# Mamba stage of a two-layer cross-attention network: new places for the scaling of the next row, for the exponentials and for one convolution, and input weights split in column parts

### What is the reference?

```python
zxbcdt = _rms(x, norm_w) @ in_proj_w              # 512 x 2320
z, xBC = zxbcdt[..., :1024], zxbcdt[..., 1024:2304]
dt = softplus(zxbcdt[..., -16:] + dt_bias)
xBC = silu(conv_b + causal 4-tap convolution of xBC)
xh, Bm, Cm = xBC[..., :1024], xBC[..., 1024:1152], xBC[..., 1152:]
decay = exp(dt * -exp(A_log)); dbx = dt[..., None] * xh
def step(h, (dec, u, bt, ct)):
    h = h * dec + u[..., None] * bt
    return h, einsum('bhpn,bn->bhp', h, ct)
y = scan(step) + D_skip * xh
out = x + _rms(y * silu(z), gnorm_w) @ out_proj_w
```

### What was edited?

ACT scales the next row's y two quarters at a time at the ends of slots 6 and 7, after the x and z of these slots, and no longer in slots 4 to 7 ahead of them. At a row's start the decay exponential is taken before C's Silu, so that it comes right after the exponential and logarithm of slot 8, and both Silus follow it. DVE convolves B before it joins and carries the older tiles. The input weights are split in three column parts (C, B and dt; then X; then Z), the first before y is scaled, the others between the first row's steps; the first identity is loaded ahead of y, with a semaphore of its own. The output weights are split at the ends of slots 0 to 3. Two buffers change places between shared and own memory.

```diff
--- before.py
+++ after.py
@@ -679,15 +679,16 @@
 
         raw = shared[:, 0:KT * (DC + HM)].rearrange("p (k n) -> p k n", k=KT)
         nw = shared[:, KT * (DC + HM):KT * (DC + HM) + KT]
-        small_loaded, eyes_loaded = s.dma("small_loaded", 5), s.dma("eyes_loaded", TQ)
+        small_loaded, eyes_loaded = s.dma("small_loaded", 5), [s.dma(f"eyes{c}_loaded") for c in range(TQ)]
         dtb_loaded, am_loaded = s.dma("dtb_loaded"), s.dma("am_loaded")
-        wi_high, wi_low, am_exp, am_ready = s.one("wi_high"), s.one("wi_low"), s.one("am_exp"), s.one("am_ready")
+        PARTS = (slice(BC, DC + HM), slice(XC, BC), slice(ZC, XC))
+        wi_high, wi_low, am_exp, am_ready = s.one("wi_high", KT), s.one("wi_low", KT), s.one("am_exp"), s.one("am_ready")
         y, ri = sb("y", [P, TQ, D]), sb("ri", [P, TQ])
         yt = [sb(f"y{h}", [P, KT, S], F32R) for h in "hl"]
-        cv, xs, sz = part(2, S), part(3, S), part(3, S)
+        cv, xs, sz = sb("cv", [P, 2, S]), part(3, S), part(3, S)
         gm, cp = part(GR, 2, S), part(2, 2, LATE)
         xp, xw, hs = sb("xp", [P, 2, TQ, P]), sb("xw", [P, TQ - 1, P]), sb("hs", [P, TQ - 1, P])
-        u, sq, ssq = part(2, S), sb("sq", [P, S]), sb("ssq", [P, 2, S])
+        u, sq, ssq = part(2, S), sb("sq", [P, S]), part(2, S)
         us = [sb(f"us{h}", [P, 2, S], F32R) for h in "hl"]
         bk, ct, g = sb("bk", [P, TQ, P]), sb("ct", [P, S]), sb("g", [P, S])
         v, ex, ul = sb("v", [HM, S]), sb("ex", [HM, S]), sb("ul", [HM, S])
@@ -740,7 +741,7 @@
                 def project(b, bank, column, width, summed):
                     w.wait_ge(yt_low, b * TQ + TQ - 1)
                     for k in range(KT):
-                        w.wait_ge(wi_low, k)
+                        w.wait_ge(wi_low, 0 if column >= BC else 1 if column >= XC else 2, k)
                         done = mm3(e, ps[0:width, bank, :], [w_[:, k, column:column + width] for w_ in wi], [y_[:, k, :] for y_ in yt], k == 0, k == KT - 1)
                     done.then_inc(summed.sem, 1)
 
@@ -810,7 +811,7 @@
                         done.then_inc(o_step.sem, 1)
 
                 def turn_y(b, q):
-                    w.wait_ge(eyes_loaded)
+                    w.wait_ge(eyes_loaded[0])
                     w.wait_ge(y_scaled, b * TQ + q)
                     if q >= 2:
                         w.wait_ge(yt_low, b * TQ + q - 2)
@@ -949,23 +950,19 @@
                 for j in range(2):
                     e.dma_start(skip[j * 64:(j + 1) * 64, :], a["skip"].rearrange("(m j) -> j m", j=2)[j:j + 1, :].broadcast_to([64, MI]),
                                 allow_slow_non_contiguous=True).then_inc(small_loaded.sem, 16)
-                for k in range(KT):
-                    e.activation(wi[0][:, k, :], raw[:, k, :], ACT.Copy, scale=nw[:, k:k + 1]).then_inc(wi_high.sem, 1)
-                    if k == 1:
-                        for q in range(TQ):
-                            scale_y(0, q)
-                w.wait_ge(am_loaded)
-                e.activation(am[:], am[:], ACT.Exp).then_inc(am_exp.sem, 1)
-                w.wait_ge(small_loaded)
+                def split_weights(n):
+                    for k in range(KT):
+                        e.activation(wi[0][:, k, PARTS[n]], raw[:, k, PARTS[n]], ACT.Copy, scale=nw[:, k:k + 1]).then_inc(wi_high.sem, 1)
+
+                split_weights(0)
+                for q in range(TQ):
+                    scale_y(0, q)
                 for t in SLOTS:
-                    for m in range(2 * t, min(2 * t + 2, MI)) if t >= 0 else ():
-                        w.wait_ge(wo_loaded[m % TQ], m // TQ)
-                        e.activation(wo[0][:, m, :], y[:, m % TQ, :], ACT.Copy, scale=gw[:, m:m + 1]).then_inc(wo_high.sem, 1)
                     for b in batch_at(t, 0):
-                        finish_cb(b, 0)
                         w.wait_ge(dt_ready, b)
                         w.wait_ge(am_ready)
                         e.activation(ex[:], v[:], ACT.Exp, scale=am[:, 0:1]).then_inc(decay.sem, 1)
+                        finish_cb(b, 0)
                         finish_cb(b, 1)
                     for b in batch_at(t, 1):
                         w.wait_ge(small_turned, b)
@@ -996,12 +993,23 @@
                     for b in made_ready(t):
                         for q in range(TQ):
                             split_y(b, q)
+                        if t < 0:
+                            split_weights(1)
+                            w.wait_ge(small_loaded)
                         tap_cb(b, 0)
+                        if t < 0:
+                            split_weights(2)
+                            w.wait_ge(am_loaded)
+                            e.activation(am[:], am[:], ACT.Exp).then_inc(am_exp.sem, 1)
                     for b, m in tile_of(t):
-                        if m >= TQ and b + 1 < rows:
-                            scale_y(b + 1, m - TQ)
                         finish_x(b, m)
                         finish_z(b, m)
+                        if m >= MI - 2 and b + 1 < rows:
+                            for q in range(2 * (m - MI + 2), 2 * (m - MI + 2) + 2):
+                                scale_y(b + 1, q)
+                    for m in range(2 * t, min(2 * t + 2, MI)) if t >= 0 else ():
+                        w.wait_ge(wo_loaded[m % TQ], m // TQ)
+                        e.activation(wo[0][:, m, :], y[:, m % TQ, :], ACT.Copy, scale=gw[:, m:m + 1]).then_inc(wo_high.sem, 1)
                     for b in made_ready(t):
                         w.wait_ge(dt_negated, b)
                         e.preload_act_table_set("natural_log_exp_and_others")
@@ -1075,31 +1083,27 @@
 
                 e.memset(ones[:], 1.0)
                 e.memset(d1[:], 0.0)
-                for k in range(KT):
-                    w.wait_ge(wi_high, k)
-                    e.scalar_tensor_tensor(out=wi[1][:, k, :], in0=raw[:, k, :], scalar=nw[:, k:k + 1],
-                                           in1=wi[0][:, k, :].bitcast(F32), op0=ALU.mult, op1=ALU.subtract).then_inc(wi_low.sem, 1)
-                w.wait_ge(am_exp)
-                e.tensor_scalar(am[:], am[:], -1.0, None, ALU.mult).then_inc(am_ready.sem, 1)
-                for loaded in (small_loaded, eyes_loaded, dtb_loaded):
-                    w.wait_ge(loaded)
+                def split_weights(n):
+                    for k in range(KT):
+                        w.wait_ge(wi_high, n, k)
+                        e.scalar_tensor_tensor(out=wi[1][:, k, PARTS[n]], in0=raw[:, k, PARTS[n]], scalar=nw[:, k:k + 1],
+                                               in1=wi[0][:, k, PARTS[n]].bitcast(F32), op0=ALU.mult, op1=ALU.subtract).then_inc(wi_low.sem, 1)
+
+                split_weights(0)
 
                 for t in SLOTS:
-                    for m in range(2 * t, min(2 * t + 2, MI)) if t >= 0 else ():
-                        w.wait_ge(wo_high, m)
-                        e.scalar_tensor_tensor(out=wo[1][:, m, :], in0=y[:, m % TQ, :], scalar=gw[:, m:m + 1], in1=wo[0][:, m, :].bitcast(F32),
-                                               op0=ALU.mult, op1=ALU.subtract).then_inc(wo_low.sem, 1)
                     for b in batch_at(t, 0):
                         w.wait_ge(dt_log, b)
                         e.tensor_tensor(ul[:], ul[:], ex[:], ALU.subtract).then_inc(dt_fixed.sem, 1)
                         w.wait_ge(dt_fixed, b)
                         e.scalar_tensor_tensor(out=v[:], in0=v[:], scalar=0.0, in1=ul[:], op0=ALU.max, op1=ALU.add).then_inc(dt_ready.sem, 1)
+                    for b in batch_at(t, 0):
+                        convolve(b, 3, ZX, (BC - XC) // P, 1, cb_tap, b, 1, cb_conv)
                     for b, m in tile_of(t - 3):
                         join(b, m)
                     for b, m in tile_of(t - 2):
                         carry(b, m)
                     for b in batch_at(t, 0):
-                        convolve(b, 3, ZX, (BC - XC) // P, 1, cb_tap, b, 1, cb_conv)
                         w.wait_ge(decay, b)
                         e.tensor_copy(d1[:, starts], ex[:, starts]).then_inc(starts_kept.sem, 1)
                         w.wait_ge(starts_kept, b)
@@ -1126,6 +1130,10 @@
                     for b in made_ready(t):
                         split_y(b, 2)
                         split_y(b, 3)
+                        if t < 0:
+                            split_weights(1)
+                            for loaded in (small_loaded, *eyes_loaded, dtb_loaded):
+                                w.wait_ge(loaded)
                         convolve(b, 0, X, (CC - XC) // P, 0, cb_tap, b, 0, cb_conv)
                         w.wait_ge(dt_summed, b)
                         w.wait_ge(small_turned, b - 1)
@@ -1140,8 +1148,16 @@
                         e.tensor_scalar(ul[:], ex[:], 1.0, None, ALU.add).then_inc(dt_grown.sem, 1)
                         w.wait_ge(dt_grown, b)
```

(13 more changed lines are left out.)

### What does the profiler show before the change?

One profiled execution on the slowest core, in us unless ns is written; L12 is line 12 of the kernel. 1 busy time (PEld: TensorE's weight loads), 2 busy tenths in 40 slices (PEclk: granted clock), 3 DMA queues, 4 the chain that ended last, 5 costly groups with the idle time before them and its releaser, 6 DMA issues. The chain is left out here.

```text
span 3402.0 us, 49826 instructions
## 1 busy us (share of the span) xinstructions
PE 3063.2 (90%) x18376; PEld 2297.3 (68%) x18376; DVE 2196.5 (65%) x3545; ACT 1545.6 (45%) x3273; POOL 1722.4 (51%) x1605
## 2 busy tenths in 40 slices
PE   8879999983889989898998989999998958999998
PEld 7745555552777777676777777777777746777775
DVE  2168989973767667666666766666676656666643
ACT  1156777764333334333333333333333247666663
POOL 0037999983655655575566556556665701111110
PEclk9989999996999999999999999999999979999999
DMA  4322333332321232222123222222322263454423
GB/s 126 111 85 89 107 102 104 108 123 55 107 91 56 84 97 72 74 93 89 55 84 97 79 79 84 87 64 76 105 72 77 72 194 120 140 170 151 132 88 98
DMA packets 212274, 331.55 MB, mean 97 GB/s; under 512 B 67504, under 2 KB 100912, under 8 KB 211520
## 3 DMA queue, kind: packets, MB, share of 16 engines
q1 hardware_dynamic: 207008, 327.55, 30.5%
q10 hardware_dynamic: 5024, 0.81, 0.1%
HBM read 249.98 MB, written 78.32 MB: 96 GB/s over the span
## 5 line engine op out<-in xcount | busy, mean ns | idle before, releaser
L93 PE MATMUL mb_ps<-mb_yh,mb_wih 128*128 128x512 f32 (+1 forms) x1216 | 516.4, 425 | 40.8 <-DVE shared L1024 37.2
L94 PE MATMUL mb_ps<-mb_yl,mb_wih 128*128 128x512 f32 (+1 forms) x1216 | 499.1, 410 | 0.0
L95 PE MATMUL mb_ps<-mb_yh,mb_wil 128*128 128x512 f32 (+1 forms) x1216 | 497.2, 409 | 0.0
L1024 DVE SCALAR_TENSOR_TENSOR shared<-mb_ps,mb_cw,shared 128x511 f32<-128x511 f32 (+2 forms) x480 | 357.5, 745 | 148.1 <-ACT shared L904 75.5
L1162 POOL TENSOR_TENSOR mb_xw<-mb_xp,shared 128x192 f32<-128x192 f32 x256 | 214.5, 854 | 436.4 <-DVE shared L1062 383.6
L1591 POOL TENSOR_TENSOR l_sc<-l_sc,l_rs 128x616 f32<-128x616 f32 x64 | 77.9, 1217 | 515.5 <-DVE l_rs L1569 515.5
L1169 POOL TENSOR_TENSOR shared<-shared,mb_g 128x512 f32<-128x512 f32 x256 | 325.1, 1290 | 7.5 <-ACT mb_g L987 7.5
L93 PEld LDWEIGHTS mb_ps<-mb_yh,mb_wih 128*128 128x128 f32 (+1 forms) x1216 | 234.9, 193 | 108.2 <-DVE shared L1024 44.2
L1154 POOL TENSOR_TENSOR shared<-shared 128x512 f32<-128x512 f32 x128 | 164.5, 1285 | 281.3 <-DVE shared L1033 281.3
L1062 DVE TENSOR_TENSOR_SCAN shared<-shared,mb_eyes 128x512 f32<-128x512 f32 x256 | 303.4, 1221 | 0.1
L1175 POOL TENSOR_TENSOR shared<-mb_ct,shared 128x384 f32<-128x384 f32 x256 | 292.2, 1162 | 0.0
(11 more groups left out here) (212 smaller groups left out, 7223.4 us busy)
## 6 DMA issues: line engine op xcount, KB each, us to landing
shared<-scratch_decay SPq DMA_DIRECT2D x128, 512.0 KB, 5.2
shared<-scratch_prefix SPq DMA_DIRECT2D x128, 384.0 KB, 4.1
l_x_in<-in_xT SPq DMA_DIRECT2D x64, 256.0 KB, 2.7
l_xb<-in_x SPq DMA_DIRECT2D x64, 256.0 KB, 3.1
scratch_y<-l_y SPq DMA_DIRECT2D x64, 256.0 KB, 3.5
mb_y<-scratch_y SPq DMA_DIRECT2D x64, 256.0 KB, 4.5
scratch_o<-mb_y SPq DMA_DIRECT2D x64, 256.0 KB, 4.7
l_o_in<-scratch_o SPq DMA_DIRECT2D x64, 256.0 KB, 5.8
```

The costliest lines, as they stand in the source:

```text
L93: e.matmul(out, w[0], x[0], start=start, stop=False)
L94: e.matmul(out, w[0], x[1], start=False, stop=False)
L95: return e.matmul(out, w[1], x[0], start=False, stop=stop)
L1024: e.scalar_tensor_tensor(out=cv[:, ring, n:S], in0=ps[:, bank, 0:S - n], scalar=cw[:, j, k:k + 1], in1=cv[:, ring, n:S], op0=ALU.mult, op1 ...
```

### How long did it take before?

| | before |
|---|---|
| time, median of 3 (lowest to highest) | 3402.19 us (3401.5 to 3407.31) |
| profiled execution: time, span | 3403.82 us, 3402.0 us |
| PE busy, share of the span | 3063.2 us, 90% |
| DVE busy | 2196.5 us, 65% |
| ACT busy | 1545.6 us, 45% |
| POOL busy | 1722.4 us, 51% |
| mean granted TensorE clock | 0.953 of full speed |
| one row's length in the middle (1810 to 1927 us): PE busy | 107.01 of 117.00 us |

### Faster or slower?

New time over old: 0.9615, so faster.

The changed kernel takes 3273.92 us (median of 4, 3271.28 to 3278.24) against 3402.24 us before (3401.50 to 3407.31): a ratio of 0.9615, 95% interval 0.9604 to 0.9626, 128 us less. The profiled execution has a span of 3270.3 us against 3402.0 us.

What follows compares the result with a forecast made beforehand. The prediction took the Mamba stage to be bound by TensorE, with a few waits every row. Its terms, 94 + 22 + 15 + 5 = 136 us off 3402, gave 3266 us, between 3245 and 3295.

Steps and rivals of the forecast that it cites:

- Bound by TensorE, with slot 4's wait as the largest loss: Mamba stage: TensorE's slots follow without gaps except a few waits every row; the largest, in slot 4, is for y's load.
- 94 us of idle time ahead of the turn of x, from slot 4's wait: Slot 4, 15 rows: TensorE loses 97.0 us before turning x; scaling y two slots later removes 94 us.
- 22 us of clock, from the slot behind the wait: Slot after slot 4's wait: 12.83 us turn to turn against 11.37 us next, 1.46 us a row, 22 us in 15 rows.
- 15 us at the row boundary, from convolving B first and two table loads less: Row boundary: most of TensorE's 2.06 us wait for B's convolution goes, half returns; gain 1 us a row, 15 us.
- the expectation that only half of the wait would return: Row boundary: half of the removed wait was to return as a wait for the first x and z.
- 5 us at the start, from weights in parts and the first identity ahead: Stage start: TensorE begins some 8 us sooner, but two split parts stand between the first row's steps; net 5 us.
- The sum of 136 us: Whole kernel: 94 + 22 + 15 + 5 = 136 us off 3402 us, giving 3266 us.
- The way to the other side that was named: Slot 7's scaling delays y's turn and the late join delays rows' first slots, beyond slot 4's 8 us: 3415 us; slower 0.02.

### Why was the prediction right, and where its terms were not?

The main cause of the 128 us is one wait. In slot 4 of 15 rows ACT stood about 12 us for the load of the next row's y, ahead of the activations that TensorE's next transpose needs; TensorE stood 5.6 to 7.5 us for them and then ran at a granted clock of 0.50 for some 3 to 6 us. With the scalings moved two slots later and nothing else changed, the kernel took 3273.24 us against 3406.86 us; with them put back in the changed kernel, 3411.81 us against 3405.27 us. The wait came from the load's late issue together with the early place of its first use, and either one mended is enough: with the load issued ahead of tile 4's decay and prefix rows, and the scalings untouched, the kernel took 3271.29 us. The scalings' number, and their place ahead of x and z, cost nothing measurable by themselves.

Of the points of the prediction:

- *Bound by TensorE, with slot 4's wait as the largest loss.* Right. The turns of tiles 5, 6 and 7 follow each other every 11.36 us in both kernels, and without the wait so do those of tiles 4 and 5.
- *94 us of idle time ahead of the turn of x, from slot 4's wait.* Right for the long waits: all 15, together 94.7 us, went (of the 18 waits counted there two were short ones of 1 us and one of 0.2 us, not three of 1 us). But TensorE's waits ahead of the turn of x fell from 97.0 us only to 11.5 us with the scaling alone, by 85.5 us, and the stage's idle time by 83.9 us. Short waits of 1.05 us stand at 11 row boundaries in place of 2, just those where the clock stays high: at the others the slow clock hides them, since TensorE takes 6.8 us from z's projection to that turn and not 5.3 us.
- *22 us of clock, from the slot behind the wait.* Mis-sized: busy time in the stage fell by 46.1 us with the scaling alone. First, the 22 us were read from one row, 12.83 us from the turn behind the wait to the next, and that row is one of the shorter: in the 15 rows it is 12.65 to 14.13 us, 13.47 us in the mean, against 11.36 us. That makes 31.7 us. Second, the same low level stood at 13 of 15 row boundaries too, some 60 us after slot 4's wait, and with that wait gone it stood at 4, although the boundary's own stall of 2.06 us had not changed. Nine slow stretches of 1.45 us less are 13 us of busy time; but as the short waits above came back, they shorten the rows by only some 4 us. By place, then, slot 4 was worth about 126 us (94.7 and 31.7) of the 128 us.
- *15 us at the row boundary, from convolving B first and two table loads less.* Wrong: nothing. With B's convolution and the exponential moved alone, the kernel took 3412.97 us against 3406.86 us. The step that failed is the expectation that only half of the wait would return: all of it returned, as a wait for the first x and z. The stall ahead of z's projection went from 2.06 to 0.18 us, and that ahead of the first turn of x from 1.03 us, where there was one, to 2.77 us. The timeline of DVE shows what it is: B's convolution (2.3 us) went to the front, the join, the carry and the small scan moved behind it, and the convolution of the first x comes behind them all, as before. DVE of the changed kernel at a boundary:

```profile
1718.49 2.30 DVE L1032 SCALAR_TENSOR_TENSOR mb_cv<-mb_ps,mb_cw,mb_cv 128x511 f32<-128x511 f32 x3
1720.70 0.73 DVE L1041 SCALAR_TENSOR_TENSOR shared<-shared,mb_skip,mb_ps 128x512 f32<-128x512 f32 x1
...
1724.24 1.19 DVE L1116 TENSOR_TENSOR mb_dg<-mb_eyes,mb_ul 16x64 f32<-16x64 f32 x1
1725.36 2.30 DVE L1032 SCALAR_TENSOR_TENSOR mb_cv<-mb_ps,mb_cw,mb_cv 128x511 f32<-128x511 f32 x3
```

  ACT had its input ready at 1724.67 us, and DVE came free at 1725.4 us. That last 0.7 us is less than what the small product of 16 x 64 elements has gained in length: it took 1.19 us here and 0.21 us before. At all 15 boundaries it now falls into a product of POOL's and ends with it, where before it ended about 0.5 us ahead of POOL's; no run separates the two:

```profile
1724.08 1.28 POOL L1204 TENSOR_TENSOR shared<-shared,mb_sq 128x512 f32<-128x512 f32 x1 [1.26 <-ACT mb_sq L924]
```

  Two table loads a row less on ACT, 42 us in the stage, changed nothing measurable: ACT was ready here before DVE came free.
- *5 us at the start, from weights in parts and the first identity ahead.* Wrong: nothing measurable. The changed kernel took 3273.92 us, and 3272.66 us with whole weights. TensorE began to turn y 12 us sooner (1.5 us of that from the stage's earlier start), but it then waited 10.41 us, while ACT stood for y's last quarter (scaled by 819.67 us, and by 816.64 us before), and so projected only 3.7 us sooner. It also waited 8.32 us in place of 6.24 us ahead of z's first projection, while DVE split the Z part (4.85 us) ahead of B's convolution. The first turn of B comes 53.4 us after the stage's first DVE instruction, and came 53.2 us after it before.

The sum of 136 us is near the measured 128 us partly by luck, because errors cancel: 10 us too much idle time and 20 us for boundary and start that gave nothing, against 24 us too little clock. That leaves 130 us, which is what the stage by itself gained. The way to the other side that was named, that late work at the row boundary costs more than slot 4 gives back, had the sign of the boundary's own effect right (moved alone it lost 6 us), but this loss is far too small for it.

The Trainium skill's page "TensorE: Matmul & The Clock Gate", section "HAM oscillation — how this bites in real kernels", tells of a matmul kernel in which a DMA wait of about 3 to 5 us that comes back every tile throws the array to half rate each time. The trace agrees for slot 4: 15 waits of 5.6 to 7.5 us, 15 slow stretches. Here the clock fell after a shorter wait of 2.06 us as well, in 13 of 15 rows.

What stays open: why the boundary's stall of 2.06 us brought the low clock in 13 of 15 rows with slot 4's wait, and in only 4, 6 and 5 of 15 in the three kernels that kept this stall and lost the wait (scalings behind x and z, scalings ahead of them, load issued sooner). The runs show that it went with the wait; they do not tell the wait's own after-effect from a matter of how the rows, now of an even 109.4 us, fall in time. That in these three kernels the low clock stands at the first three boundaries and again at the last one to three speaks for the second, but does not show it.

### What carries over to other kernels?

When an engine that runs in program order must use a load, ask when that load is issued and not only how long it takes: here it stood in SP's queue behind a transfer that waited for the slot's last outputs, and one step moved, in SP's order or in ACT's, gave all of the 128 us. Price such a wait with its clock, over all rows and not one, and look for low clock in the whole period and not only behind the wait. A stall at a seam, where several engines hand over in a row, was not removed here by exchanging two pieces on one engine: look first at what that engine does next, since the work pushed back can become the next wait.

### What did the runs show of the hardware?

TensorE's granted clock fell to its lower level (0.50; matmuls of 512 columns 0.43 us apart in place of 0.23 us) in the rows of the kernel before: behind the waits of 5.6 to 7.5 us it was low from the first matmul on, and behind those of 2.06 us it fell 0 to 1.7 us after the matmuls had begun again, mostly at full rate. It stayed low for about 3 to 6 us. The shortest wait with a fall behind it was 1.78 us (changed kernel, 877 us); the same wait in the kernel before had none. The stall of 2.06 us had no such effect in 11 of 15 rows once a longer stall some 60 us ahead of it was gone. A table load on ACT took 1.28 us, and the activation behind it began at once (load at 1907.07 us, activation at 1908.36 us). One small DVE product (16 x 64 elements) took 0.21 us at every row boundary before and 1.19 us at every one after, where it ran at the same time as a product on POOL; that the one holds up the other is likely from the times, but no run tests it.
